# Four edits to a two-layer graph network: own scratch for row sums, gamma on ScalarE, earlier weight sums, interleaved transposes

**Profile.** One profiled execution on the slowest core, in us unless ns is written; L12 is line 12 of the kernel. 1 busy time (PEld: TensorE's weight loads), 2 busy tenths in 40 slices (PEclk: granted clock), 3 DMA queues, 4 the chain that ended last, 5 costly groups with the idle time before them and its releaser, 6 DMA issues.

```text
span 1060.9 us, 18874 instructions
## 1 busy us (share of the span) xinstructions
PE 1035.3 (98%) x6160; PEld 920.7 (87%) x6160; DVE 734.6 (69%) x1614; ACT 358.8 (34%) x800; POOL 373.6 (35%) x696
## 2 busy tenths in 40 slices
PE   7997999999999999999999999999999999999998
PEld 3886898989989899888998889888898988988888
DVE  5976658775687747867488684886847777577762
ACT  2252322353223532244322533235422254223231
POOL 4734603515044250532407233081330814127030
PEclk9998999999999999999999999999999999999999
DMA  9540032710326103441035300363003720131001
GB/s 340 210 157 35 1 103 77 258 41 2 119 96 220 40 0 119 147 169 40 0 119 200 136 20 0 119 221 135 0 26 112 257 79 0 51 108 40 1 1 40
DMA packets 41713, 101.86 MB, mean 96 GB/s; under 512 B 5200, under 2 KB 21840, under 8 KB 40784
## 3 DMA queue, kind: packets, MB, share of 16 engines
q1 hardware_dynamic: 41680, 101.43, 27.2%
HBM read 93.00 MB, written 8.42 MB: 96 GB/s over the span
## 4 chain that ended last, share of the span: by engine, by line
PE 78%; DVE 11%; POOL 5%; issue 3%; ACT 2%; DMA 0%; DVEq 0%; SPq 0%; ACTq 0%; POOLq 0%
PE acc L545 16%; PE acc L421 14%; PE acc L422 13%; PE acc L524 9%; PE acc L476 5%; PE acc L490 5%; PE acc L488 4%; PE acc L507 4%; PE acc L471 2%; PE tp L515 2%; PE acc L502 2%; POOL s_sb L802 2%; POOL s_sb L804 1%; PE acc L461 1%; DVE s_sb L1029 1%
## 5 line engine op out<-in xcount | busy, mean ns | idle before, releaser
L421 PE MATMUL acc<-tiles_sb,H 128*128 128x256 f32 (+1 forms) x1024 | 250.8, 287 | 7.9 <-DVE g_sb L920 7.9
L422 PE MATMUL acc<-tiles_sb,H 128*128 128x256 f32 x1024 | 245.4, 281 | 0.0
L545 PE MATMUL acc<-plain_sb,adjT_in 128*128 128x257 f32 x1024 | 223.2, 379 | 0.0
L545 PEld LDWEIGHTS acc<-plain_sb,adjT_in 128*128 128x128 f32 x1024 | 193.1, 189 | 29.3 <-issue 0.5
L421 PEld LDWEIGHTS acc<-tiles_sb,H 128*128 128x128 f32 x1024 | 193.3, 189 | 11.1 <-DVE g_sb L920 9.5
L422 PEld LDWEIGHTS acc<-tiles_sb,H 128*128 128x128 f32 x1024 | 193.5, 189 | 0.4
L761 POOL TENSOR_TENSOR neg_mean<-zero,x_mv 128x1 f32<-128x1 f32 x64 | 20.5, 320 | 306.5 <-DVE x_mv L1035 306.5
L524 PE MATMUL acc<-w_sb,hnT 128*128 128x256 f32 x512 | 119.8, 379 | 0.0
L421 PE MATMUL acc<-g_sb,HT 128*128 128x256 f32 x512 | 116.7, 276 | 0.0
L422 PE MATMUL acc<-g_sb,HT 128*128 128x256 f32 x512 | 116.6, 276 | 0.0
L920 DVE SCALAR_TENSOR_TENSOR g_sb<-acc,b_inv,g_sb 128x256 fp32r<-128x256 f32 x128 | 59.6, 481 | 70.2 <-ACT g_sb L658 70.2
(11 more groups left out here) (100 smaller groups left out, 1730.8 us busy)
## 6 DMA issues: line engine op xcount, KB each, us to landing
adj_in<-in_adj SPq DMA_DIRECT2D x64, 512.0 KB, 5.3
adjT_in<-in_adj_t SPq DMA_DIRECT2D x64, 512.0 KB, 3.3
x_sb<-in_x SPq DMA_DIRECT2D x32, 256.0 KB, 6.5
out<-s_sb SPq DMA_DIRECT2D x64, 128.0 KB, 2.7
cT_raw<-in_x_t SPq DMA_DIRECT2D x7, 1024.0 KB, 6.2
wrow<-in_adj SPq DMA_DIRECT2D x8, 512.0 KB, 3.7
mean_row<-means SPq DMA_DIRECT2D x7, 512.0 KB, 3.6
w_raw<-in_w SPq DMA_DIRECT2D x3, 512.0 KB, 7.3
```

Of the source, the lines that this page charges most:

```text
L421: nc.tensor.matmul(acc(key, t)[:, 0:wide], lhs, hi, start=(k == 0), stop=False)
L422: last = nc.tensor.matmul(acc(key, t)[:, 0:F], lhs, lo, start=False, stop=(k == NT - 1))
L545: last = nc.tensor.matmul(acc("A", i)[:, 0:F + 1], adjT_in[:, i % SLOTS, k, :], zb1[:, k, :], start=(k == 0), stop=(k == NT - 1))
```

**Starting point.**

- median of 3 runs: 1064.27 us (1063.1 to 1064.65)
- the profiled execution's own time: 1062.96 us
- its span in the profile: 1060.9 us
- TensorE matmul busy: 1035.3 us (98%)
- VectorE busy: 734.6 us (69%)
- ScalarE busy: 358.8 us (34%)
- GpSimd busy: 373.6 us (35%)
- granted TensorE clock, mean: 0.997

**Task.**

```python
h = relu(layernorm(x))                                   # plain, no gain
x = x + relu(concat(h, adj @ h / max(rowsum(adj), 1e-6)) @ W.T)      # layer 0
h = relu(layernorm(x))
H = (adj != 0)
Be = 1 / H.sum(axis=0);  Dn = 1 / (H @ w)                # 0 where the sum is 0
conv(v, W, b) = Dn * (H @ (Be * (H.T @ (v @ W.T)))) + b
t = relu(conv(h, W1, b1))
x = x + (h + conv(layernorm(t) * gamma + beta, W2, b2))...   # y + h, added to x
```

**Modification.**

`d_scrap` gets bytes of its own, and the waits of `sum_d` on `s_ready` and `h_split` go. The product of W2 and gamma goes from VectorE (after `invert_d`) to ScalarE (after the eight `make_g_hi` of C1). `sum_weights` is cut in two: beta's product stands between the two halves of C1's first five tiles, the column sums stand after the second part of C2, and `center_w2` after that part's split. In batch 0 the transposes of the next pair of tiles stand behind the first tile of a pair and no longer ahead of it.

```diff
-        d_scrap = shared("d_scrap", [P, N], BF16, h_at)
+        d_scrap = sb("d_scrap", [P, N], BF16)
...
-            def first_tiles(b, key, tiles, early, sem_, count):
+            def first_tiles(b, key, tiles, early, sem_, count, between=None):
...
+                if between:
+                    between()
...
-            def sum_weights():
+            def product_beta():
                 pe.wait_ge(tp_drained, PAIRS + TP_BANKS)
                 pe.wait_ge(w2_loaded, 2 * DMA)
                 ... 4 matmuls of beta_cols and w2_raw ...
+            def sum_weights():
                 pe.wait_ge(ones_set, 2)
                 pe.wait_ge(w2_scaled, DT)
                 ... 4 matmuls of ones_sb and w2_sb ...
...
                     if first:
+                        step_z_plain(i)
                         if i % 2 == 0 and i + 2 < NT:
                             transpose_c0(i // 2 + 1)
-                        step_z_plain(i)
...
-                first_tiles(b, "C1", FIRST, NT - 2, h_split, lambda k: tile(b, k))
+                first_tiles(b, "C1", FIRST, NT - 2, h_split, lambda k: tile(b, k), product_beta if first else None)
...
                     step_c2(b, n)
-                if first:
-                    sum_weights()
+                    if first and n == 1:
+                        sum_weights()
...
+            def scale_w2():      # ScalarE
+                act.wait_ge(w2_loaded, 2 * DMA)
+                for d in range(DT):
+                    act.wait_ge(rows_loaded, 3 * DMA)
+                    nc.scalar.activation(w2_sb[:, d, :], w2_raw[:, d, :], ACT.Copy, scale=gamma_sb[:, d:d + 1]).then_inc(w2_scaled, 1)
...
                     make_g_hi(b, "C1", e)
+                if first:
+                    scale_w2()
...
-                    if not first:
-                        dve.wait_ge(s_ready, b * NT)
...
-                dve.wait_ge(h_split, tile(b, NT - 1))
-                dve.wait_ge(s_ready, tile(b, NT - 1))
                 sum_d(b, done)
...
                     split_u(b, n)
+                    if first and n == 1:
+                        center_w2()
                 invert_d(b)
-                if first:
-                    scale_w2()
...
                 if first:
-                    center_w2()
                     dve.wait_ge(w0_ready, 1)
```

More of the change, by code:

```diff
@@ L146, in build @@
         mean_row = sb("mean_row", [P, P, NT])
-        h_at = nc.sbuf_base
         h_sb = sb("h_sb", [P, 2, F])
-        d_scrap = shared("d_scrap", [P, N], BF16, h_at)
+        d_scrap = sb("d_scrap", [P, N], BF16)
         cross_at = nc.sbuf_base
@@ L878, in mask_rows, with sum_d @@
                 nc.vector.tensor_scalar(H[:, i, :], adj_in[:, i % SLOTS, :], 0.0, None, ALU.not_equal).then_inc(H_set, 1)
-            def sum_d(b, i, first=False):
+            def sum_d(b, i):
                 dve.wait_ge(H_set, tile(b, i))
@@ L934, in split_c @@
                                                in1=top, op0=ALU.mult, op1=ALU.add).then_inc(cD_ready, 1)
[L936 to L941, removed]
             def center_w2():
@@ L1014, in graph @@
                 if first:
-                    sum_d(b, 0, first=True)
+                    sum_d(b, 0)
                 for i in range(NT):
```

**After the run.** Change in run time: -1.2%.

The changed kernel takes 1050.55 us (median of 4 runs, 1049.77 to 1053.89) where the kernel before, timed beside it, takes 1063.8 us (1063.1 to 1064.65). The ratio is 0.9881, with a 95% interval of 0.9858 to 0.9904: 13.25 us, or 1.2%, less. The two profiled executions, 1062.96 and 1050.6 us, have spans of 1060.9 and 1048.8 us, 12.1 us apart.

What follows compares the result with a forecast made beforehand. The prediction took TensorE, busy in 1035.3 of 1060.9 us, to bound the kernel. It summed 6.9 us (seven later batches) and 6.6 us (batch 0) to 13.5 us less, giving 1050.8 us, range 1047.5 to 1055.5.

Steps and rivals of the forecast that it cites:

- the wait at C1's first bank would vanish with the scratch: C1's first bank, each batch: VectorE starts 1.5 us earlier, more than TensorE's wait of about 1.0 us, which vanishes.
- the row sum would be stretched beside GpSimd: Row sum ahead of C1's drains: running beside GpSimd's residual may stretch it; half a microsecond of that fits.
- The forecast's way to a slower kernel: Row sum only trades its wait for a stall, batch 0's join stays late: about 1066 us; chance of slower 0.02.
- batch 0 would swap its 6.0 us wait for one of 1.5 to 2.5 us: Batch 0, first transposes of t: new 1.5 to 2.5 us wait for the join; start near 93.8 instead of 100.4 us.
- the 2 to 3 us that were forecast: Batch 0, GpSimd's split of W0: its second step, ending at 89.2 us, slips by 2 to 3 us.
- the moved transposes of the opening would cost 1.2 us: Opening: second pair's transposes, moved behind the first product, lie in TensorE's stream and cost 1.2 us, counted in the 6.6.
- 6.6 us of batch 0 would last to the end: Batch 0: transposes of t come 6.6 us earlier, opening's loss included; all of it entered in the final sum.
- own scratch would give 7 x 1.0 = 6.9 us: C1's first bank in the seven batches behind the first: the vanished wait gives 7 x 1.0 = 6.9 us.
- the 13.5 that were forecast: Whole kernel: 6.9 us from the later batches plus 6.6 us from batch 0, 13.5 us less in all.

**Why the prediction was right in its sum, and where a step was off.**

The main cause of the 13.25 us is that two waits of TensorE, which was busy in 98% of the span, are gone or shorter: 7.9 us for the drain of C1's first bank became 0.3, and the 6.0 us for W2 times gamma in batch 0, with half rate behind them, became 2.3 us at full rate. Both parts were measured alone. Own scratch for the row sums, put into the kernel before as the only edit, gives 7.5 us (1055.86 against 1063.4 us; 6.5 in the span of the profile). The edits of batch 0 without it give 5.1 us (1058.26 us; 4.6 in the span).

- **That the wait at C1's first bank would vanish with the scratch: right.** VectorE's row sum waited 1.5 us for GpSimd, and the bank behind it came 1.0 us late for TensorE in every batch. With own scratch 7.9 us of that wait become 0.3, and from batch to batch the changed kernel gains about 1.0 us more. With the scratch put back on the shared bytes, and the other edits kept, 7.2 us of the wait and VectorE's 11.9 us are there again.
- **That the row sum would be stretched beside GpSimd, and that half a microsecond of it fits: right, with almost nothing to spare.** The row sum grew from 1.22 to 1.76 us, and the addition on GpSimd from 0.73 to 1.60. VectorE's lead shrinks to about 1.0 us, as much as TensorE's wait had been; 0.25 us of wait stay in batch 1. The Trainium skill, page "GPSIMD Engine Reference", section 1, "Specifications", says that GpSimd's SBUF interfaces are shared with VectorE and contended by instructions with two SBUF inputs; the row sum reads two tensors in SBUF, and the trace agrees with 1.22 and 1.76 us. The forecast's way to a slower kernel, a row sum held as long as it had waited and a join as late as before, did not come: the row sum lost 0.54 us of the 1.5, and the first join of batch 0 started at 91.14 us and not at 95.08.
- **That batch 0 would swap its 6.0 us wait for one of 1.5 to 2.5 us behind GpSimd's split of W0, with the transposes of t near 93.8 us: right.** The wait is 2.27 us and they start at 93.49 us. The split's second step slipped from 89.2 to 90.9 us, 1.7 us, a little less than the 2 to 3 us that were forecast. The sums also lost their half rate: the column sums' eight records take 1.89 us, and the granted clock between 80 and 96 us is 1.00, where it was 0.79.
- **That the moved transposes of the opening would cost 1.2 us: the direction was right, the size was too large.** The 1.2 us is what four of them took from 8.8 us on, twice the 0.60 us that four take later (the profile's granted clock reads 1.00 there all the same). Where they stand now they fill 0.44 us. In three kernels with them ahead of the first product and three with them behind, A starts on average 0.86 us later with them behind. That is the term: 0.86 and not 1.2 us.
- **That 6.6 us of batch 0 would last to the end: this step missed.** At the transposes of t batch 0 is 6.9 us ahead, but only 5.9 at the start of batch 1's Z stage and 5.5 at the start of its C1 stage. With TensorE earlier the joins on VectorE come late once more (a wait of 0.5 us for the third tile's t, at 99.75 us), and in batch 1's Z stage TensorE waits 0.7 us for a drain, where it waited 0.3. The sum went from the transposes of t straight to the end and put these losses at nothing.
- **That own scratch would give 7 x 1.0 = 6.9 us in the batches behind the first: right, with a small slip in the sum.** Of the eight waits' 7.9 us batch 0 has 1.2, so 6.7 us are left for the seven others. From the start of batch 1's C1 to the end the changed kernel gains 6.6 us. In the kernel before with own scratch alone, batch 0's share was lost again in batch 1's Z stage, in a wait of 1.4 us that had been 0.3.

So the two terms of the trace, 5.5 and 6.6 us, add up to 12.1 us and not to the 13.5 that were forecast. That the measured 13.25 us, the difference of the medians, came so near to 13.5 is in part luck: the interval of that difference reaches from 10.2 to 15.1 us, and runs of one kernel differ by up to 1.55 us (before) and 4.1 us (after).

What in batch 0 removes the wait is the early product of W2 with gamma on ScalarE. With the sums put back behind C2's third part and that product left early on ScalarE, the kernel took 1050.05 us, no more than the 1050.55 of the whole change. So the new places of the sums inside the convolutions bought nothing that the runs show, and the new order of the opening's transposes cost something: with it alone undone, one run took 1049.57 us, and batch 0's transposes of t started 1.1 us earlier.

The 0.86 us of the opening can be put together from the records, as an estimate. The four transposes fill 0.44 us. The products start 0.86 us apart at first and 0.43 later; this spacing falls at about 12.2 to 13.1 us with the transposes ahead of the first product and at 13.2 to 13.9 us with them behind, on average 0.8 us later, and half of that, 0.4 us, is lost. Not settled is why it falls later. TensorE stands idle until the first product where it used to transpose from 8.8 us on, but the moment varies by 0.9 us among kernels with the same order, and no run varied that alone. Nor does a run tell whether gamma's product gains by its engine or by its earlier place.

**What to carry to other kernels.**

A throwaway output that shares bytes with live data couples two engines; look for it where an engine waits for one whose result it does not use. Giving it bytes of its own was worth 7.5 us here (6.5 in the profile), nearly 1.0 us in each batch but the first, on the engine that bounds the kernel. When a wait is removed, ask which wait ends next (here GpSimd's split of W0, which kept 2.3 of 6.0 us), and whether the freed instruction now runs beside something that slows it.

**What the runs showed of the hardware that was not expected.**

- Beside a row sum on VectorE that reads two SBUF tensors, GpSimd's addition took 1.60 us and not 0.73, and the row sum 1.76 and not 1.22: running at the same time cost 0.87 and 0.54 us. The ends look like turns taken: if the row sum (from 196.68 us) stood until the first addition ended at 197.35 and then took its 1.22 us, it would end at 198.57, and it ended at 198.44; if the second addition stood until then, it would end at 199.17, and it ended at 199.03. This is an estimate; the profile does not tell standing from working. Another row sum of the changed kernel, at 83.38 us beside a GpSimd operation on 128x8 tensors, took 1.21 us.
- A VectorE instruction can be held much longer. In the kernel before, the product of two 128x8 tensors (`d_inv`) took 2.11 us in batch 0, from 84.28 to 86.39 us, and ended as GpSimd's subtraction on W0 (84.03 to 86.36 us) did; in the changed kernel the same product took 0.17 us, at 89.56 us, beside another step of that split, a multiplication by a constant (87.83 to 90.93 us). That does not clear the multiplication: in the kernel before, `d_cross` on 128x8 took 1.01 us as it began (86.50 us), and 0.17 in the changed kernel. There it was a 128x512 operation on VectorE that met the subtraction (85.35 to 87.74 us): it took 2.15 us from 86.14 us on, and 0.69 elsewhere.
- Behind the same wait of 2.27 us for t TensorE's clock went two ways. In the changed kernel the granted clock between 96 and 100 us was 1.00; with the scratch put back on the shared bytes it was 0.66, a part of it at half clock, and the eight matmuls behind the second transposes took 2.60 us and not 1.97.
